# All low parts of the weights on VectorE in a two-layer conditioned attention kernel

## The edit

The 13 subtractions on GpSimd become subtractions on VectorE, at places in VectorE's list that the diff shows; GpSimd's other work keeps its order. One semaphore counts all low parts in place of two.

```diff
@@ -61,9 +61,8 @@
           + [("w", 1, OW, h) for h in range(2)])
 PLACE = {piece: i for i, piece in enumerate(PIECES)}
 
-ON_VECTOR = [PLACE["w", 0, KW, 0], PLACE["w", 0, QW, 0], PLACE["w", 0, QW, 1]]
+ON_VECTOR = [PLACE["w", n, m, h] for n in range(2) for m in (KW, QW, VW, OW) for h in range(2)]
 UPPERS = [i for i, x in enumerate(PIECES) if x[0] == "w"]
-ON_POOL = [i for i, x in enumerate(PIECES) if x[0] == "w" and i not in ON_VECTOR]
 
 
 
@@ -249,8 +248,8 @@
                 "zeroed ident_done ones_done consts_done attn_cleared rows_cleared rows_step offsets_formed rows_done mask_rows_done valid_done "
                 "counted cond_tanh_done cond_done off_done pick_done picks_cleared wide_cleared v_cleared chain").split()]
 
-        (w_upper, w_lower_v, w_lower_p, emb_used, emb_copied, emb_turned, emb_read, film_done) = [
-            sem(n) for n in "w_upper w_lower_v w_lower_p emb_used emb_copied emb_turned emb_read film_done".split()]
+        (w_upper, w_lower, emb_used, emb_copied, emb_turned, emb_read, film_done) = [
+            sem(n) for n in "w_upper w_lower emb_used emb_copied emb_turned emb_read film_done".split()]
 
         (stats_done, moments_done, eps_added, rstd_done, x_normed, x_turned, x_scaled_a, x_scaled_v,
          xhi_a, xhi_v, xlo_done) = [
@@ -282,10 +281,7 @@
 
         def lower_ready(eng, i):
 
-            if i in ON_VECTOR:
-                eng.wait_ge(w_lower_v, ON_VECTOR.index(i) + 1)
-            else:
-                eng.wait_ge(w_lower_p, ON_POOL.index(i) + 1)
+            eng.wait_ge(w_lower, ON_VECTOR.index(i) + 1)
 
         def weights_ready(eng, n, m):
             if (n, m) == (0, KW):
@@ -395,14 +391,6 @@
                                         in1=k_inv[:, 4 * h:4 * h + 4].unsqueeze(2).broadcast_to([P, 4, T]),
                                         op=ALU.mult).then_inc(k_scaled, 1)
 
-            def lower(n, m, h):
-
-                i = PLACE["w", n, m, h]
-                pool.wait_ge(w_upper, UPPERS.index(i) + 1)
-                nc.gpsimd.tensor_tensor(out=w_lo[:, m, 2 * h:2 * h + 2].rearrange("p c d -> p (c d)"), in0=raw[:, slot_of(i)],
-                                        in1=w_hi[:, m, 2 * h:2 * h + 2].bitcast(F32).rearrange("p c d -> p (c d)"),
-                                        op=ALU.subtract).then_inc(w_lower_p, 1)
-
             def clear_wide(tensor):
                 nc.gpsimd.memset(tensor.bitcast(F32), 0.0).then_inc(wide_cleared, 1)
 
@@ -428,7 +416,6 @@
             pool.wait_ge(consts_done, 2)
             root(0)
 
-            lower(0, KW, 1)
             nc.gpsimd.memset(attn[:], 0.0).then_inc(attn_cleared, 1)
             pool.wait_ge(attn_cleared, 1)
             for j in range(HC):
@@ -437,31 +424,20 @@
             clear_wide(k_wide[:])
             clear_wide(q_wide[:, 1, 0:2])
             clear_wide(q_wide[:, 1, 2:4])
-            lower(0, VW, 0)
-            lower(0, VW, 1)
             root(1)
             k_scale(0, 0)
             k_scale(0, 1)
             bias_res(0)
             bias_res(1)
-            lower(0, OW, 0)
-            lower(0, OW, 1)
-
             y_root(0, 0)
             y_root(0, 1)
-            lower(1, KW, 0)
-            lower(1, KW, 1)
             k_scale(1, 0)
             k_scale(1, 1)
-            lower(1, QW, 0)
             root(2)
-            lower(1, QW, 1)
 
             pool.wait_ge(rows_done, 2)
             pool.wait_ge(mask_rows_done, 1)
             pool.wait_ge(counted, 1)
-            lower(1, VW, 0)
-            lower(1, VW, 1)
             clear_wide(q_wide[:, 0, 0:2])
 
             pool.wait_ge(y_done, 2 * PAIRS)
@@ -473,10 +449,7 @@
             v_mask(0, 0)
             root(3)
             v_mask(0, 1)
-            lower(1, OW, 0)
             y_root(2, 0)
-            lower(1, OW, 1)
-
             y_root(2, 1)
             bias_res(3)
             v_mask(1, 0)
@@ -1100,12 +1073,12 @@
                 nc.vector.tensor_tensor(out=xT_lo[:, last], in0=x_cols[:, last], in1=xT_hi[:, last].bitcast(F32),
                                         op=ALU.subtract).then_inc(xlo_done, 1)
 
-            def lower_weight(m, h):
-                i = PLACE["w", 0, m, h]
+            def lower_weight(n, m, h):
+                i = PLACE["w", n, m, h]
                 dve.wait_ge(w_upper, UPPERS.index(i) + 1)
                 nc.vector.tensor_tensor(out=w_lo[:, m, 2 * h:2 * h + 2].rearrange("p c d -> p (c d)"), in0=raw[:, slot_of(i)],
                                         in1=w_hi[:, m, 2 * h:2 * h + 2].bitcast(F32).rearrange("p c d -> p (c d)"),
-                                        op=ALU.subtract).then_inc(w_lower_v, 1)
+                                        op=ALU.subtract).then_inc(w_lower, 1)
 
             def k_shift(p, h):
                 src = bank_a[:, h].rearrange("p (f t) -> p f t", t=T)
@@ -1320,20 +1293,23 @@
             dve.wait_ge(mask_row_in, 16)
             nc.vector.tensor_scalar(mask_rows[64:65], mask_row[64:65], 1.0, None, ALU.is_equal).then_inc(mask_rows_done, 1)
             x_norm(0)
-            lower_weight(KW, 0)
+            lower_weight(0, KW, 0)
             dve.wait_ge(cols_in, 16)
             x_scale(0)
             x_parts(0)
+            lower_weight(0, KW, 1)
             rows_parts(1)
             offsets()
-            lower_weight(QW, 0)
-            lower_weight(QW, 1)
+            lower_weight(0, QW, 0)
+            lower_weight(0, QW, 1)
             rows_parts(0)
             k_shift(0, 0)
             x_stats(1)
             silu_of_condition()
             k_shift(0, 1)
             x_norm(1)
+            lower_weight(0, VW, 0)
+            lower_weight(0, VW, 1)
             k_sums(0, 0)
             q_shift(0, 0)
             k_sums(0, 1)
@@ -1349,6 +1325,8 @@
             attn_blocks(0, 1)
             read_embedding(0)
             film_of(0)
+            lower_weight(0, OW, 0)
+            lower_weight(0, OW, 1)
 
             y_read_out(0, 0)
             k_shift(1, 0)
@@ -1366,16 +1344,22 @@
             u_lower(0, 1)
             k_sums(1, 0)
             k_sums(1, 1)
+            lower_weight(1, KW, 0)
+            lower_weight(1, KW, 1)
             v_read_out(1, 0)
             out_add(0, 0)
             out_add(0, 1)
             x_stats(2)
             v_read_out(1, 1)
+            lower_weight(1, QW, 0)
+            lower_weight(1, QW, 1)
             x_norm(2)
             x_scale(2)
             x_parts(2)
             attn_blocks(1, 0)
             attn_blocks(1, 1)
+            lower_weight(1, VW, 0)
+            lower_weight(1, VW, 1)
 
             k_lower(0, 0)
             y_read_out(1, 0)
@@ -1411,6 +1395,8 @@
             x_parts(3)
             y_read_out(2, 0)
             y_norm(2, 0)
+            lower_weight(1, OW, 0)
+            lower_weight(1, OW, 1)
 
             k_lower(1, 0)
             y_read_out(2, 1)
```

## What the kernel has to compute

```python
# x (32, 128, 512) f32, emb (32, 1024) f32; each of Wq, Wk, Wv, W_out is (512, 512)
xn = layer_norm(x)
q, k, v = xn @ Wq + bq, xn @ Wk + bk, xn @ Wv + bv
# layer 0                                        # layer 1
q = softmax(q, axis=-1); k = softmax(k, axis=2)  # att = softmax(q @ k^T + mask, axis=2)
y = q @ (k^T @ v)                                # y = att @ v
scale, shift = split(silu(emb) @ W_emb + b_emb)
h = layer_norm(y) * (1 + scale) + shift
x = x + silu(h) @ W_out + b_out
```

## Baseline

| | |
|---|---|
| time, median of 3 runs | 203.15 us (203.08 to 203.3) |
| profiled execution: span of its slowest core (of all: 196.7 to 201.1) | 201.1 us |
| TensorE (PE) busy | 176.5 us, 88% |
| VectorE (DVE) busy | 141.8 us, 71% |
| GpSimd (POOL) busy | 74.6 us, 37% |
| GpSimd's 13 low parts | 32.0 us, 2477 ns mean |
| GpSimd's clears of k_wide and the second half of q_wide | 16.70 to 23.70 us |
| chain of waits that ended last | PE 57%, DVE 24%, issue 8%, DMA 6%, POOL 1% |
| idle time of VectorE at 93.6 us, before the first low part of kT (line 1164) | 1.02 us |

### One profiled run, no edit

One profiled execution on the slowest core, in us unless ns is written; L12 is line 12 of the kernel. 1 busy time (PEld: TensorE's weight loads), 2 busy tenths in 40 slices (PEclk: granted clock), 3 DMA queues, 4 the chain that ended last, 5 costly groups with the idle time before them and its releaser, 6 DMA issues.

```text
span 201.1 us, 3529 instructions; the slowest of 8 cores (196.7 to 201.1 us)
## 1 busy us (share of the span) xinstructions
PE 176.5 (88%) x1128; PEld 145.8 (72%) x1128; DVE 141.8 (71%) x280; ACT 64.5 (32%) x104; POOL 74.6 (37%) x73
## 2 busy tenths in 40 slices
PE   6647809999997888869989799999999999999993
PEld 6647707766896666768949467678999787788971
DVE  4489998896598999877795539842657897223771
ACT  0292141116425137364124100355322410334440
POOL 2259775490091823919890201104614020201100
PEclk9996976999999999999999999999999999999999
DMA  4999056326884060231458995000005093100002
GB/s 98 284 318 337 23 183 236 108 100 209 259 259 114 7 205 1 68 140 46 166 108 226 256 195 161 0 3 0 0 3 104 11 173 83 52 3 0 0 0 104
DMA packets 12331, 23.35 MB, mean 116 GB/s; under 512 B 1173, under 2 KB 7317, under 8 KB 12186
## 3 DMA queue, kind: packets, MB, share of 16 engines
q1 hardware_dynamic: 12024, 23.09, 40.4%
q10 hardware_dynamic: 290, 0.05, 0.2%
HBM read 18.94 MB, written 1.05 MB: 99 GB/s over the span
## 4 chain that ended last, share of the span: by engine, by line
PE 57%; DVE 24%; issue 8%; DMA 6%; POOL 1%; ACT 1%; DVEq 1%; SPq 0%; POOLq 0%; ACTq 0%
PE bank_y L839 4%; PE bank_y L953 4%; DMA raw<-stream 4%; PE bank_t L953 4%; PE bank_t L860 4%; DVE rows_raw L1295 3%; PE bank_a L928 3%; PE bank_a L736 3%; PE bank_a L715 3%; PE bank_b L928 3%; PE bank_b L715 3%; DMA res<-x 3%; DVE yz L1216 2%; DVE xt L1079 2%; PE bank_b L736 2%
## 5 line engine op out<-in xcount | busy, mean ns | idle before, releaser
L402 POOL TENSOR_TENSOR w_lo<-raw,w_hi 128x1024 fp32r<-128x1024 f32 x13 | 32.0, 2477 | 27.5 <-ACT w_hi L497 27.5
L736 PE MATMUL bank_a<-xT_hi,w_hi 128*128 128x256 f32 x64 | 17.2, 300 | 2.8 <-DVE xT_hi L1095 2.8
L497 ACT CAST w_hi<-raw 128x1024 fp32r<-128x1024 f32 x16 | 16.1, 1043 | 7.7 <-PE bank_a L757 4.7
L412 POOL TENSOR_TENSOR v<-v,cols_sb 128x512 f32<-128x512 f32 x4 | 4.5, 1117 | 33.9 <-DVE v L1148 33.9
L736 PE MATMUL bank_a<-xT_hi,w_lo 128*128 128x256 f32 x64 | 16.8, 293 | 0.0
L736 PEld LDWEIGHTS bank_a<-xT_hi,w_hi 128*128 128x128 f32 x64 | 12.7, 199 | 3.1 <-issue 3.1
L692 PE MATMUL bank_a<-ident 128*128 128x128 f32 x80 | 11.9, 318 | 1.9 <-POOL ident L421 1.9
L692 PEld LDWEIGHTS bank_a<-ident 128*128 128x128 f32 x80 | 11.5, 233 | 1.9 <-issue 1.9
L736 PEld LDWEIGHTS bank_a<-xT_hi,w_lo 128*128 128x128 f32 x64 | 12.8, 200 | 0.0
L1216 DVE TENSOR_SCALAR yz<-yz,y_moments,y_rstd 128x512 f32<-128x512 f32 x8 | 10.0, 1248 | 3.6 <-POOL y_rstd L379 3.6
L715 PE MATMUL bank_b<-w_hi,xT_hi 128*128 128x512 f32 x16 | 7.5, 470 | 5.5 <-DVE bias_rows L1302 5.5
(11 more groups left out here) (189 smaller groups left out, 477.9 us busy)
## 6 DMA issues: line engine op xcount, KB each, us to landing
raw<-stream SPq DMA_DIRECT2D x32, 512.0 KB, 5.4
q_wide<-qT SPq DMA_DIRECT2D x8, 256.0 KB, 6.5
res<-x SPq DMA_DIRECT2D x2, 512.0 KB, 8.5
wide_rows<-wide SPq DMA_DIRECT2D x1, 1024.0 KB, 14.2
k_wide<-kT SPq DMA_DIRECT2D x8, 128.0 KB, 2.8
out<-res SPq DMA_DIRECT2D x4, 256.0 KB, 2.1
cols_sb<-cols ACTq DMA_DIRECT2D x1, 46.0 KB, 8.7
mask_cols_sb<-mask_cols ACTq DMA_DIRECT2D x1, 2.0 KB, 5.7
```

The lines of the kernel that those rows point to most:

```text
L402: nc.gpsimd.tensor_tensor(out=w_lo[:, m, 2 * h:2 * h + 2].rearrange("p c d -> p (c d)"), in0=raw[:, slot_of(i)], in1=w_hi[:, m, 2 * h:2 * ...
L497: nc.scalar.copy(w_hi[:, m, 2 * h:2 * h + 2].rearrange("p c d -> p (c d)"), raw[:, slot_of(i)]).then_inc(w_upper, 1)
L736: nc.tensor.matmul(out, w[:, m, c, f * P:(f + 1) * P], xT_hi[:, c].rearrange("p s t -> p (s t)"), start=(c == 0 and w is w_hi), stop=False)
```

## Timing with the edit

Slower: a run takes 1.7% more time than it did.

The changed kernel takes 206.35 us (205.55 to 207.18, four runs) against 203.12 us beside it: a ratio of 1.0169, 95% interval 1.0135 to 1.0203. It is slower by 3.2 us. The forecast was 202.7 us, with a range of 200.3 to 205.0.

What follows compares the result with a forecast made beforehand. VectorE's order was taken to set the pace up to about 104 us, and TensorE to be full from 129 us. Terms of -1.1, -1.65, +0.9, 0 and +1.4 summed to -0.45: 202.7 us, range 200.3 to 205.0.

Steps and rivals of the forecast that it cites:

- The start: Up to the embedding: key products begin some 6 us later and meet the query products without an idle gap, about -1.1 us.
- After the embedding: VectorE's stretch behind the embedding: two waits beside GpSimd go, one pair of low parts comes, -1.65 us.
- layer 0's second half: VectorE there: one wait beside GpSimd goes, one pair of low parts comes, +0.9 us.
- Around the third normalisation: VectorE there: a pair of low parts takes the place of a wait, 0 us.
- Before VectorE's first operation on layer 1's keys: Before the first key rest of layer 1: a pair comes against 1.02 us of idle time, +1.4 us.
- The full end of TensorE: From 129 us TensorE is full to the end, so the change should cost nothing there.
- The way named to the other side: Late key products without gain, TensorE absorbing half of the 1.65 us, added pairs remaining: 204.6 us; slower had chance 0.36.

## Review

### Why the prediction was wrong

**The main cause.** The forecast was a loss on VectorE paid for by larger gains; the gains came out too small and the loss too large. In the mean of the cores the forecast's sum was -0.45 us and the measured one +3.13. The loss: layer 1's K, Q and V pairs (a pair is the two low parts of one weight matrix) lie where VectorE's order sets the pace. From 60 to 120 us the changed kernel lost 4.07 us (1.72 - 0.40 + 1.85 + 0.90), and with layer 1's eight low parts alone on VectorE it took 207.72 us, 2.3% more than before. The gain: layer 0's part, which was to pay for that, brought only 0.94 us. Its V pair was formed at the place in VectorE's list where it ended at 35.0 us in the mean, 4 us later than on the slower GpSimd (31.0), and until then it held two buffers of the ring. The loads behind it landed late (42.6 us on the slowest core), and TensorE waited for these embedding pieces on every core, 1.48 us more in the mean. With that pair formed before a shift of k and a normalisation instead of behind them, and nothing else changed, this wait was gone on every core and the kernel took 202.81 us, 3.5 us less; 1.7 us of that is the wait and the low clock behind it, and 0.85 us came back in a later stretch where TensorE's clock no longer fell.

- **The start was forecast at -1.1 us and came to -0.18**, the largest of four misses of 0.8 to 0.9 us. The forecast let the query products no longer start cold behind an idle gap. That step held and was undersized: the key products began 6 us later (15.4 to 21.2 us in the mean), the first query product only 0.36 us later, and the stretch from there to the end of the first v product fell by 2.24 us. What the sum left out is the ring: a low part on VectorE's list is also the release of a load. The wait for that load took back 1.48 us, and the low clock behind it 0.22.
- **After the embedding, two waits were to go and one pair to come: -1.65 forecast, -0.76 measured.** On the slowest core the two operations fell from 2.2 to 0.18 us each as forecast. But the size was read from that core alone, where the stretch took 7.94 us; over the eight cores it took 5.34 to 8.05 us before, 7.04 in the mean, and 6.28 after. On one core none of these operations had waited.
- **In layer 0's second half, one wait was to go and one pair to come: +0.9 forecast, +1.72 measured.** The returned wait is there (0.54 us against 2.09), but the K pair took 3.44 us and not 2.45, and GpSimd's scaling of k beside it 3.02 us against 2.04 before, on every core: run side by side, each took about 1 us longer. The operation that GpSimd kept was not looked at.
- **Around the third normalisation a pair was to stand in place of a wait: 0 forecast, -0.40 measured,** nearly even.
- **Before VectorE's first operation on layer 1's keys, a pair was to come against 1.02 us of idle time: +1.4 forecast, +1.85 measured.** VectorE's own part was right: without the low clock the stretch took 7.39 us before (five cores) and, in the changed kernel with products that nothing reads added in TensorE's gaps, 8.80 us, which is +1.41. The rest is TensorE's clock, which was low there on all eight cores of the changed kernel (0.87 us) and on three of the kernel before (0.43 us in the mean).
- **In the 25 us behind it nothing was forecast, and +0.90 measured.** This is the clock too. In the changed kernel five cores ran at the low clock there and took 25.9 to 26.2 us, against 24.4 on cores without a delay: 1.0 us in the mean. A sixth waited 1.72 us for an embedding load at full clock; such waits made 0.36 us of the mean before. With the added products the stretch took 24.52 us, below the 24.72 of before. In both stretches together these products brought 1.97 us, and in time they brought 206.35 down to 204.74 us. That VectorE's longer path opens gaps (3.2 and 1.7 us at 83 to 90 us) after which TensorE runs at half its clock was no term of the sum.
- **The full end of TensorE held:** from unit 3's statistics to the end 78.18 us in both kernels, with layer 1's O pair in it free.
- **The way named to the other side, 204.6 us,** had the clears stop the first normalisation, the key products start late without a gain behind them, and TensorE absorb half of the 1.65 us. The clears did stop it, by 0.55 us (1.55 against 1.00), but the gain behind the late key products came. About half of the 1.65 us was indeed missing, but by the spread between the cores: in the changed kernel VectorE goes from the O pair to the next stretch without a wait for TensorE.

The parts do not add. With only layer 0's low parts on VectorE, and the V pair early, the kernel took 201.94 us, 0.53% less than before, and not the 198 to 200.5 us that two independent causes would have given. Its 2.5 us gained up to 60 us was cut by 1.8 us in the stretch before layer 1's keys, by a wait of VectorE beside GpSimd's V pair and by TensorE's clock. So the 4.65 us that layer 1's pairs cost alone is no fixed price: with layer 0's low parts on VectorE and the V pair early, they raise the time only from 201.94 to 202.81 us. Why the clock falls behind one gap and not behind another is left open: at the last turning of y it fell behind 1.81 us on one core of the changed kernel and held behind 2.14 us on another.

The Trainium skill, in "SBUF — State Buffer", section "Who interferes with whom", says that of VectorE and GpSimd the one that comes second to their common ports is blocked fully for the other's whole instruction. The trace agrees and shows more: the first cast, 0.43 us at another place, took 4.80 us (14.26 to 19.06 us) beside the clears; it began during one clear and ended only after the two behind it, which ran to 18.78 us.

### What to carry to other kernels

Moving work to an engine that does it twice as fast also moves the moment at which its input buffer comes free: follow each moved instruction to the load that waits for it, and to who reads that load, before counting the saving. Read the size of a wait from all cores, not from the slowest one, and count beside VectorE's longer path what TensorE loses in clock after each gap that it opens. Order within an engine's list can be worth more than the choice of the engine: two instructions placed some 2.2 us earlier were worth 3.5 us here, and that with TensorE's clock, which held in the one order and fell in the other.

### What the hardware showed that I had not expected

TensorE's clock fell after short gaps, and not always: after an idle time of 2.14 us four transposes took 1.09 us and not 0.63 on the slowest core of the changed kernel, while after the same 2.14 us they took 0.63 us on four cores of the kernel with the V pair earlier, at the full clock. The slowest core of the kernel before was idle for 2.29 us, and the eight transposes of unit 2 behind it took 1.06 us, the full speed; three other cores of it fell to the low clock there. A subtraction of two tensors on VectorE was not held up by GpSimd's clears (1.21 us at 11.21 us, during them), but two of them beside GpSimd's scaling of k took 3.44 us instead of 2.36; a cast was held up by the clears for 4.4 us, past the end of the one during which it began.
